# LSTM step: the module choice stored four times side by side, and c copied to all modules' rows by one 128-wide matmul

### What does this kernel compute?

```python
def layer(h, c, x_t):                                   # one step, per batch row
    sel_in = concatenate([h, c, x_t]); logits = sel_in @ W_sel.T + b_sel
    onehot = one_hot(argmax(logits), 4)
    g_all = einsum(x_t, W_ih) + einsum(h, W_hh) + b_ih + b_hh      # all 4 modules
    i, f, g, o = split(einsum('bsg,bs->bg', g_all, onehot), 4)
    c2 = sigmoid(f) * c + sigmoid(i) * tanh(g)
    h2 = sigmoid(o) * tanh(c2)
```

### What was edited?

`sel` becomes 128 x 128: four copies of its former 32 columns, one for each module. VectorE writes the choice to all four copies in one instruction that reads the same 8 columns of the constants four times. The copy to `cr` is one matmul with all 128 columns of `sel` as its weights, where four matmuls wrote 32-row blocks one by one. The constant for the first step gets the same form.

```diff
--- before.py
+++ after.py
@@ -47,7 +47,7 @@
 BROWS = 64 + 2 * S
 
 K_ID, K_CENTRE, K_MEAN, K_TIE, K_PLACE, K_PICK, K_SEL0 = range(7)
-WIDTHS = [C, C, C, S, C, GROUP * ROW, 2 * ROW]
+WIDTHS = [C, C, C, S, C, WIN, S * WIN]
 COLS = [sum(WIDTHS[:n]) for n in range(len(WIDTHS) + 1)]
 
 
@@ -78,7 +78,7 @@
         xz = sb("xz", [C, ROW * T + 2])
         hs = sb("hs", [C, ROW * (T + 1) + 2])
         cs = sb("cs", [C, ROW * (T + 1)])
-        sel = [sb(f"sel{i}", [C, WIN]) for i in range(GROUP)]
+        sel = [sb(f"sel{i}", [C, S * WIN]) for i in range(GROUP)]
         busy = sb("busy", [C, 512], bf16)
         s_z = sem("state_zeroed")
         kc = sb("kc", [128, COLS[-1]])
@@ -820,7 +820,7 @@
             s_ob, s_out = sem("out_ready"), [sem(f"out_stored{i}") for i in range(2)]
             block = p.enter_context(nc.Block())
 
-            ENTRY_FILL, FILL = 16, 0
+            ENTRY_FILL = 16
 
             def steps(k):
                 return min(SPAN, T - k * SPAN)
@@ -938,12 +938,10 @@
                         nc.tensor.matmul(cr[:, 0:HF], hs[:, 0:C], hs[:, 0:HF], start=True, stop=True).then_inc(s_ig, 1)
                     if k + 1 < GROUPS:
                         prepare(k + 1, tt)
-                    if FILL:
-                        keep_clock(FILL)
 
                     nxt = (tt + 1) % GROUP
-                    which = sel[tt][:, ROW * nxt:ROW * (nxt + 1)] if t else const(K_SEL0)[:, ROW:2 * ROW]
-                    spread = sel[tt][:, 0:ROW * (nxt + 1)] if t else const(K_SEL0)
+                    picked = sel[tt] if t else const(K_SEL0)
+                    which = picked[:, ROW * nxt:ROW * (nxt + 1)]
 
                     if t:
                         pe.wait_ge(s_sel, t)
@@ -959,9 +957,7 @@
                         if t:
 
                             pe.wait_ge(s_c2, t)
-                        for s in range(S):
-                            last = nc.tensor.matmul(cr[32 * s:32 * s + ROW * (nxt + 1), 0:HF], spread, (c2 if t else uu)[:, :], start=True, stop=True)
-                        last.then_inc(s_crep, 1)
+                        nc.tensor.matmul(cr[:, 0:HF], picked[:, :], (c2 if t else uu)[:, :], start=True, stop=True).then_inc(s_crep, 1)
 
             @block.scalar
             def _(act):
@@ -999,8 +995,9 @@
                     if t:
 
                         dve.wait_ge(s_m, t)
-                        nc.vector.tensor_scalar(sel[tt][:, ROW * nxt:ROW * (nxt + 1)], const(K_PICK)[:, ROW * tt:ROW * (tt + 1)], behind[:, 0:1], 0.5,
-                                                ALU.is_gt, ALU.mult).then_inc(s_sel, 1)
+                        nc.vector.tensor_scalar(sel[tt][:, :].rearrange("p (s w) -> p s w", s=S)[:, :, ROW * nxt:ROW * (nxt + 1)],
+                                                const(K_PICK)[:, ROW * tt:ROW * (tt + 1)].rearrange("p (s w) -> p s w", s=1).broadcast_to([C, S, ROW]),
+                                                behind[:, 0:1], 0.5, ALU.is_gt, ALU.mult).then_inc(s_sel, 1)
 
                         dve.wait_ge(s_tf, t)
                         dve.wait_ge(s_crep, t)
@@ -1042,7 +1039,9 @@
 
     pick = 0.5 * (used[:, None] == np.arange(WIN)[None, :])
     put(K_PICK, pick)
-    put(K_SEL0, np.concatenate([np.zeros((128, ROW)), pick[:, 0:ROW] * (module == 0)[:, None]], 1))
+    sel0 = np.zeros((128, S, WIN))
+    sel0[:, :, ROW:2 * ROW] = (pick[:, 0:ROW] * (module == 0)[:, None])[:, None]
+    put(K_SEL0, sel0.reshape(128, S * WIN))
     return k
```

### What does the profiler show before the change?

How to read it: one execution, slowest core, us unless ns; L and a number is a source line. 1 busy time by engine, 2 the same in 40 slices (tenths; PEclk the granted TensorE clock), 3 DMA queues, 4 the chain that set the end, 5 groups by cost and what they waited for, 6 DMA issues and landing times.

```text
span 1658.8 us, 100650 instructions; the slowest of 8 cores (1617.3 to 1658.8 us)
## 1 busy us (share of the span) xinstructions
PE 1500.9 (90%) x46164; PEld 1151.0 (69%) x46164; DVE 635.4 (38%) x2783; ACT 690.0 (42%) x3750; POOL 66.7 (4%) x172
## 2 busy tenths in 40 slices
PE   8963999989999999999999999999899999999998
PEld 3341666667777777777777777777777777777777
DVE  1253457523333333333333333333333333333333
ACT  2242447734444444444444444444344444444444
POOL 2031111100000000000000000000000000000000
PEclk9965559979999999999999999999999999999999
DMA  9106133000000000000000000000000000000000
GB/s 229 42 29 169 25 51 51 2 2 5 6 5 6 5 6 5 6 5 6 5 6 5 6 5 6 5 6 5 6 5 6 5 6 5 6 5 6 5 6 6
DMA packets 15779, 31.90 MB, mean 19 GB/s; under 512 B 2444, under 2 KB 10780, under 8 KB 15100
## 3 DMA queue, kind: packets, MB, share of 16 engines
q1 hardware_dynamic: 15356, 25.46, 7.1%
HBM read 19.36 MB, written 6.09 MB: 15 GB/s over the span
## 4 chain that ended last, share of the span: by engine, by line
issue 73%; PE 5%; POOL 1%; DVE 0%; ACT 0%; POOLq 0%; DVEq 0%
PE g_ig L898 1%; PE g_lf L911 1%; PE g_lf L898 1%; POOL ob L854 1%; PE g_o L898 0%; PE cr L963 0%; PE g_lf L905 0%; PE fill L861 0%; PE g_ig L872 0%; PE g_o L911 0%; PE g_lf L872 0%; PE g_o L872 0%; PE g_ig L865 0%; PE cr L920 0%; ACT tig L979 0%
## 5 line engine op out<-in xcount | busy, mean ns | idle before, releaser
L898 PE MATMUL g_ig<-wh,hs 128*16 128x128 f32 (+3 forms) x7920 | 332.7, 274 | 17.7 <-issue 17.0
L1002 DVE TENSOR_SCALAR sel<-kc,behind 128x8 f32<-128x8 f32 x495 | 114.6, 231 | 451.4 <-ACT over L975 451.4
L898 PE MATMUL g_o<-wh,hs 128*16 128x64 f32 (+3 forms) x7920 | 230.7, 220 | 25.1 <-issue 24.6
L975 ACT ACTIVATE over<-g_lf 128x4 f32<-128x4 f32 x495 | 85.8, 173 | 370.9 <-PE g_lf L898 370.9
L898 PE MATMUL g_lf<-wh,hs 128*16 128x68 f32 (+3 forms) x7920 | 228.2, 227 | 8.2 <-issue 7.4
L898 PEld LDWEIGHTS g_ig<-wh,hs 128*16 128x16 f32 (+3 forms) x7920 | 206.6, 100 | 32.6 <-issue 32.2
L898 PEld LDWEIGHTS g_o<-wh,hs 128*16 128x16 f32 (+3 forms) x7920 | 186.0, 100 | 35.1 <-issue 34.8
L986 ACT ACTIVATE tc<-g_lf 128x4 f32<-128x4 f32 x496 | 86.4, 174 | 293.8 <-PE g_lf L911 293.6
L1020 DVE SCALAR_TENSOR_TENSOR hs<-g_o,tc 128x4 f32<-128x4 f32 x496 | 80.6, 163 | 267.6 <-ACT tc L986 258.1
L979 ACT ACTIVATE tig<-g_ig 128x128 f32<-128x128 f32 x496 | 138.1, 278 | 73.4 <-PE g_ig L898 39.6
L963 PE MATMUL cr<-c,sel 128*24 128x64 f32 (+3 forms) x3952 | 158.5, 226 | 5.2 <-issue 5.2
(11 more groups left out here) (138 smaller groups left out, 2082.9 us busy)
## 6 DMA issues: line engine op xcount, KB each, us to landing
X<-x_dram SPq DMA_DIRECT2D x31, 250.0 KB, 10.7
q_stack<-q_scratch SPq DMA_DIRECT2D x24, 124.0 KB
k_stack<-k_scratch SPq DMA_DIRECT2D x24, 124.0 KB
v_scratch<-vt SPq DMA_DIRECT2D x4, 496.0 KB
vx<-v_scratch SPq DMA_DIRECT2D x4, 496.0 KB
q_scratch<-parts SPq DMA_DIRECT2D x4, 372.0 KB
k_scratch<-parts SPq DMA_DIRECT2D x4, 372.0 KB
wx<-w_ih_dram SPq DMA_DIRECT2D x1, 1040.0 KB
```

Source lines behind the costliest of these rows:

```text
L898: last = nc.tensor.matmul(bank[32 * s:32 * s + m, 0:n], hs[:, at:at + m], wh[:, s, half, cols], start=False, stop=True, skip_group_check=True)
L975: nc.scalar.activation(over[:, :], lf[:, 0:S], ACT.Relu, accum_out=behind[:, :]).then_inc(s_m, 1)
L1002: nc.vector.tensor_scalar(sel[tt][:, ROW * nxt:ROW * (nxt + 1)], const(K_PICK)[:, ROW * tt:ROW * (tt + 1)], behind[:, 0:1], 0.5, ALU.is_gt ...
```

### What were the times without the change?

| | before |
|---|---|
| time, median of 3 | 1643.34 us (1643.17 to 1688.94) |
| profiled execution: time, span | 1660.61 us, 1658.8 us |
| spans of the 8 cores | 1617.3 to 1658.8 us |
| PE busy, matmul instructions | 1500.9 us (90%), 46164 |
| DVE, ACT busy | 635.4 us (38%), 690.0 us (42%) |
| granted clock, 600 to 1500 us | 0.99 to 1.00 |
| PE idle with no releaser ("issue"), 600 to 1500 us, summed over lines | 61.9 us |

### What was predicted before the run?

The prediction took tanh(c), h and the state products to carry each step, with cr in their shadow. Fewer instructions take 6 us off TensorE's stops: 1643.3 - 6 = 1637 us, 8 in 10 between 1615 and 1650 us.

### What happened to the run time?

New time over old: 0.960, so faster.

The changed kernel takes 1588.95 us (median, 1572.62 to 1646.32), the kernel before 1648.61 us beside it: a ratio of 0.960, 95% interval 0.948 to 0.973. That is about 60 us by the medians; the two profiled executions lie 88 us apart (1658.8 and 1570.5 us of span), and the single times spread by 2.8% before (1643.17 to 1688.94 us) and by 4.7% after.

The account below looks back on a forecast made before the run.

Parts of the forecast that it names:

- What carries the end of the step: End of each LSTM step: tanh(c), h, then the state products carry it; cr runs in their shadow, nothing gained or lost.
- the length of the product: Copy to cr: two 128-wide records end no later than about 1005.76, in place of eight busy for 0.31 us from 1005.45.
- The way to the other side: End of step: weight width changes drain TensorE twice, c products slip past h by 0.05 us, 1668 us; chance of slower 0.05.
- The wider store: VectorE's choice write: 8 to 32 elements a partition, perhaps 0.03 us more, mostly hidden.
- The reason given: For the store's being hidden: VectorE idle 92.5 us before the 496 uu, 0.19 us each, for ScalarE's tanh.
- The step that failed: TensorE's stops over the LSTM: cr's 3,952 records becoming about 990, 6.4% of 46,164, takes 6 us off.
- The size of the stops: TensorE's mid-stream stops: 61.9 us of the 900 us in the table, about 90 us over the LSTM.
- The other way: TensorE's stops fall by half because instruction supply just falls short: about 1600 us; chance of faster by over 2% 0.11.

### Why was the prediction wrong?

The prediction forecast 1637 us, with a range of 1615 to 1650 us, and the kernel took 1588.95 us. The main cause of the gain is that TensorE's instruction stream ran short in the old kernel. Each step of the new one has 12 of TensorE's 178 instructions fewer (matmuls and weight loads), and the stops at block ends, gaps of over 0.28 us between two starts that stand 256 instructions apart or a multiple of it, fell from 222 with 133 us to 93 with 47 us (medians of the eight cores). That is 86 us of stops against 77 us that the LSTM lost. That the number of instructions does it, and not the wide product, was shown both ways: the old kernel with 12 instructions per step left out of the c part of the logits (three modules of four) took 1587.6 us, a ratio of 0.9525, and the new kernel with small matmuls of 64 moving columns added up to the old number took 0.9% more than the old kernel. With 4 moving columns in them it took 37 us more than the old one, most of it in steps at the lower clock.

**What carries the end of the step was read rightly, the length of the product was not.** The prediction said that the copy to `cr` runs in the shadow of tanh(c) and h, and that two wide records in place of eight gain nothing there. In the trace after, the state products start 0.42 us after the copy starts, as before (medians of some 3,900 steps); without stops the LSTM is 1157 us in both kernels. But the two wide records were to end no later than the eight, 0.31 us after the start, and they last 0.43 us. The way to the other side, drains that push the c products past h, did not come: the c products' loads start 0.07 us later after the copy than before (0.37 against 0.30 us), and h is still what ends last. The Trainium skill says, on the page TensorEngine Tiling (Array Packing), under Key Properties, that changing the tiling mode drains TensorE. The later start after a full-width product is in keeping with that, but no run here measured a drain by itself.

**The store was read rightly.** The wider store of the choice was put at perhaps 0.03 us more, mostly hidden. It went from 231 to 242 ns in the mean, and with the store alone changed the time stayed at a ratio of 1.0006 (0.996 to 1.0052). The reason given was looser than its row: of VectorE's 92.5 us of idle time ahead of `uu`, the page puts 51.0 us down to ScalarE's tanh.

**The step that failed is that the stops shrink in proportion to the number of instructions.** The prediction took 6.4% fewer instructions for 6.4% off about 90 us of stops, 6 us. The stops are the remainder of a race between a block's arrival and the work on the block ahead of it. In the old kernel, a packet of instructions starts in the queue that brings them; TensorE starts on the new block 2.56 us later in the median where it stopped for it, never under 2.1 us; and the next packet starts 1.18 us after that. Together this is a cycle of about 3.74 us for 256 instructions. In every kernel here the mean of a cycle was at least 3.72 us (medians of the cores), though single blocks passed in about 3.1 us. At the pace without stops of 2.337 us a step, 256 instructions last 256 / 178.3 x 2.337 = 3.36 us in the old kernel and 3.60 us in the new one. Against 3.72 us the lack is 0.36 us a block over 345 blocks, 124 us, and 0.12 us over 322 blocks, 39 us; measured are 133 and 47 us. So 6.7% fewer instructions take off two thirds of the stops. With 12 more per step the same sum gives 3.14 us, 0.58 us over 368 blocks, 213 us (measured 207), and that kernel took 88 us more than the old one; with 12 fewer than the new kernel a block lasts 3.88 us, nothing is lacking, and 8 us of stops were left.

**The size of the stops was too small as well.** The prediction scaled the 61.9 us of "issue" between 600 and 1500 us to 90 us. Such idle time is counted only from the modelled end of the last matmul in flight: in a stop in mid-stream at 1006.8 us of the old trace it is 0.39 us, where no weight load is in flight for 0.56 us. Counted from start to start, the stops of the same core and stretch were 100 us, and those of the LSTM 133 us (median of the cores).

**The other way was named and given too little weight.** The prediction had the case that the stops fall by half because the supply just falls short, at about 1600 us, and gave only 0.11 to faster by over 2%. It put 45 us on that case; the stops lost 86 us and the time some 60 us. What would have told is in the old trace alone: the stops stand 256 records apart, and 256 records take 3.74 us there although the step's own chain needs only 3.36 us for them.

The Trainium skill, on the page Runtime: NRT & Kernel Launch, under Instruction fetch mechanics, says that the sequencer fetches instructions in 16 KiB blocks of 256 while it runs the current ones, and that the cost of crossing such a boundary is mostly hidden. The first part agrees with these traces: packets of 16,384 bytes, stops 256 records apart. The second doesn't hold for this kernel: two of three crossings cost over 0.28 us, 133 us in sum, and here the measurement decides.

What sets the 1.18 us from the first instruction of a block to the next packet, and why the packet isn't asked for sooner, stays open; no run here varied it. Open too is how much of the earlier start of the LSTM (345 against 357 us) belongs to the change: kernels that are alike up to there differ by as much.

### What carries over to other kernels?

Where TensorE runs many small matmuls, count its instructions, weight loads, matmuls and semaphore instructions, against time: here 256 of them took no less than about 3.72 us on average, or 14.5 ns each. A stop in mid-stream with no releaser that comes back every 256 records says that the kernel is over this rate. Then instructions taken out are worth their full share of the block's time even in a shadow, as at the two places tried here: 12 more per step cost 88 us, 12 fewer saved 60 to 80 us, until the step's own chain is reached. Look at the start-to-start gaps, not at busy shares: TensorE was busy for 90% of the span before and 94% after.

### What did the runs show of the hardware?

The mean period of 256 instructions stays at 3.72 to 3.79 us over a range of 166 to 190 records per step (3.83 us where the clock fell), although the packet itself takes only 0.9 to 1.4 us and the instruction queue's share is 1.5% of the span. That points to a delay rather than to bandwidth; no run varied either.

Small matmuls went with a lower clock. With twenty-four matmuls of 4 moving columns added per four steps, the LSTM was at 1.2 GHz for 84 us (median of the eight cores of one execution), with the same number of 64 moving columns for 39 us, and in the kernels without added matmuls for 3 to 7 us (24 of 64 columns added to the old kernel: 15 us). The first of these took 37 us more than the kernel before beside it (1707.27 against 1669.83 us), the second 13 us (1666.64 against 1653.9 us). The two ran on different chips; the kernel with the store alone changed, on the chip of the first, was at 1.2 GHz for 7 us.
